# Two-layer graph attention on one core: the first layer's mask moves wholly to TensorE and its code conversion wholly to GpSimd

**Profiler page.** How to read it: one execution, slowest core, us unless ns; L and a number is a source line. 1 busy time by engine, 2 the same in 40 slices (tenths; PEclk the granted TensorE clock), 3 DMA queues, 4 the chain that set the end, 5 groups by cost and what they waited for, 6 DMA issues and landing times.

```text
span 1267.3 us, 24437 instructions
## 1 busy us (share of the span) xinstructions
PE 1040.4 (82%) x7719; PEld 735.8 (58%) x7719; DVE 1084.2 (86%) x1986; ACT 875.5 (69%) x1155; POOL 338.1 (27%) x43
## 2 busy tenths in 40 slices
PE   1477867868768778688687696899999999999998
PEld 0255645645555556455455574477777777777776
DVE  6989999998998998999989985778888888888886
ACT  3476655645646556556456485899999999999996
POOL 4266354453453543544534500000000000000000
PEclk9798888888988888888889797699999999999999
DMA  6345242342432423423324101112222122222210
GB/s 209 116 183 199 114 186 100 139 159 99 164 133 99 182 116 120 178 99 144 154 99 170 63 34 68 68 69 93 83 72 70 70 100 75 71 70 74 100 40 10
DMA packets 23864, 139.26 MB, mean 110 GB/s; under 512 B 3088, under 2 KB 11408, under 8 KB 11536
## 3 DMA queue, kind: packets, MB, share of 16 engines
q1 hardware_dynamic: 23824, 138.75, 29.5%
HBM read 103.09 MB, written 35.65 MB: 109 GB/s over the span
## 4 chain that ended last, share of the span: by engine, by line
PE 58%; DVE 22%; issue 9%; ACT 5%; DVEq 1%; ACTq 0%
PE tp L430 16%; PE ov L445 15%; DVE product L700 15%; PE ov L447 8%; PE zp L421 8%; PE zp L419 6%; DVE pT_lo L820 2%; ACT prob L608 2%; DVE prob L802 2%; ACT pT_hi L614 2%; PE zp L415 2%; PE zp L416 2%; PE zp L417 2%; DVE steep L791 1%; DVE hcat L760 1%
## 5 line engine op out<-in xcount | busy, mean ns | idle before, releaser
L614 ACT ACTIVATE pT_hi<-tp 128x512 f16<-128x512 f32 x512 | 305.6, 597 | 334.8 <-PE tp L430 323.7
L820 DVE TENSOR_TENSOR pT_lo<-tp,pT_hi 128x512 f16<-128x512 f32 x512 | 382.9, 748 | 150.6 <-ACT pT_hi L614 146.0
L430 PE MATMUL tp<-ident,prob 128*128 128x128 f32 x2048 | 333.3, 289 | 153.8 <-DVE pT_lo L820 153.7
L350 POOL TENSOR_SCALAR code<-adj_in 128x3072 bf16<-128x3072 int32 x32 | 336.8, 10524 | 386.9 <-DVE steep L791 333.6
L445 PE MATMUL ov<-hcat,pT_hi 128*128 128x257 f16 x2048 | 404.9, 289 | 4.0 <-DVE pT_lo L820 3.7
L447 PE MATMUL ov<-hcat,pT_lo 128*128 128x129 f16 x2048 | 387.4, 228 | 0.0
L430 PEld LDWEIGHTS tp<-ident,prob 128*128 128x128 f32 x2048 | 248.8, 149 | 201.9 <-DVE pT_lo L820 145.5
L802 DVE CUSTOM_DVE_ANT_0 prob<-zp,steep,sscale 128x1024 f32<-128x1024 f32 x256 | 326.1, 1274 | 3.7 <-ACT steep L602 2.9
L608 ACT ACTIVATE prob<-prob,negmax 128x1024 f32<-128x1024 f32 x256 | 291.9, 1140 | 2.0 <-DVE negmax L809 2.0
L445 PEld LDWEIGHTS ov<-hcat,pT_hi 128*128 128x128 f16 x2048 | 209.2, 102 | 40.8 <-DVE pT_lo L820 6.0
L447 PEld LDWEIGHTS ov<-hcat,pT_lo 128*128 128x128 f16 x2048 | 212.0, 103 | 4.4
(11 more groups left out here) (99 smaller groups left out, 491.5 us busy)
## 6 DMA issues: line engine op xcount, KB each, us to landing
adj_in<-in_adj_dram SPq DMA_DIRECT2D x32, 2048.0 KB, 9.1
codes_kept<-code SPq DMA_DIRECT2D x32, 1024.0 KB, 4.8
code<-codes_kept SPq DMA_DIRECT2D x32, 1024.0 KB, 4.8
xs<-in_x_dram SPq DMA_DIRECT2D x4, 512.0 KB, 8.0
out_dram<-res SPq DMA_DIRECT2D x32, 64.0 KB, 1.6
w0all<-in_L_gnn_W_dram SPq DMA_DIRECT2D x1, 256.0 KB, 4.1
w1s<-in_L_gnn_W_dram SPq DMA_DIRECT2D x1, 64.0 KB, 8.0
bias<-in_L_gnn_b_dram SPq DMA_DIRECT2D x1, 2.0 KB, 4.8
```

Of the source, the lines that this page charges most:

```text
L350: nc.gpsimd.tensor_scalar(code[h][:, QW:N], adj_in[h][:, QW:N], 1, -1, ALU.subtract, ALU.max).then_inc(L[0].codes, 1)
L430: mm = nc.tensor.transpose(tp[c][:, b * P:(b + 1) * P], prob[h][:, at:at + P], ident[:, :])
L614: nc.scalar.activation(pT_hi[m % RING][:, :], tp[c][:, :], ACT.Copy).then_inc(S.hi, 1)
L820: nc.vector.tensor_tensor(pT_lo[m % RING][:, :], tp[c][:, :], pT_hi[m % RING][:, :], ALU.subtract).then_inc(S.lo, 1)
```

**Timings so far.**

| what | value |
|---|---|
| median of 3 runs | 1273.35 us (1270.21 to 1277.92) |
| span of the profiled execution | 1267.3 us |
| PE busy | 1040.4 us (82%) |
| DVE busy | 1084.2 us (86%) |
| ACT busy | 875.5 us (69%) |
| POOL busy | 338.1 us (27%) |

**Reference program.**

```python
h = jnp.maximum(_layernorm(x, axis=-1), 0.0)           # x: 4096 x 128, float32
x = x + _L0_gnn_ref(h, adj, L0_gnn_W, L0_gnn_b)        # adj: 4096 x 4096, int32, random zeros and ones here
h = jnp.maximum(_layernorm(x, axis=-1), 0.0)
x = x + _L1_gnn_ref(h, adj, L1_gnn_W, L1_gnn_a)

# layer 0, for every kind k of W (4 x 128):
e = einsum('knd,md->knm', h[None] * W[:, None, :], h) + b[:, None, None]
e = leaky_relu(e, 0.2)
alpha = where(adj == 1, e[0], -9e15)                   # adj == 2, 3, 4 take e[1], e[2], e[3]
return softmax(alpha, axis=-1) @ h
# layer 1:
h = input @ W
e = leaky_relu((h @ a1)[:, None] + (h @ a2)[None, :], 0.2)
return elu(softmax(where(adj > 0, e, -9e15), axis=1) @ h)
```

**Patch.** In quarters 0 and 2 of layer 0, VectorE added `code * 2^53` to the steep part; now TensorE adds the mask there too, with the same `far` matmul as in quarters 1 and 3. Quarter 0 of the codes was converted by VectorE; now GpSimd converts all 4096 columns in one instruction. The semaphores `masked` and `codes_first` go, and with them GpSimd's wait for the last mask addition of tile i-2. Layer 1 is not changed.

```diff
-ADDED = (0, 2)
@@ GpSimd
                 wait(pool, L[0].z, (i - 1) * QUARTERS)
-                wait(pool, L[0].masked, (i - 1) * len(ADDED))
                 wait(pool, L[0].kept[h], i_over_2 * 16)
                 settle(pool, spare)
-                nc.gpsimd.tensor_scalar(code[h][:, QW:N], adj_in[h][:, QW:N], 1, -1, ALU.subtract, ALU.max).then_inc(L[0].codes, 1)
+                nc.gpsimd.tensor_scalar(code[h][:, :], adj_in[h][:, :], 1, -1, ALU.subtract, ALU.max).then_inc(L[0].codes, 1)
@@ TensorE, logits(i, h, q)
-                    by_pe = l == 1 or q not in ADDED
-                    if l == 0 and by_pe:
+                    if l == 0:
                         pe.wait_ge(S.codes, i + 1)
...
-                            mm = nc.tensor.matmul(dst, g_lo, hT_hi[:, cols], start=False, stop=not by_pe)
+                            nc.tensor.matmul(dst, g_lo, hT_hi[:, cols], start=False, stop=False)
                         else:
                             nc.tensor.matmul(dst, t_pick[0:3, :], t_rows[0:3, cols], start=True, stop=False)
-                        if by_pe:
-                            mm = nc.tensor.matmul(dst, far[:, :], code[h][:, cols], start=False, stop=True)
+                        mm = nc.tensor.matmul(dst, far[:, :], code[h][:, cols], start=False, stop=True)
@@ VectorE
-                def add_mask(i, h, q):
-
-                    cols = slice(q * QW, (q + 1) * QW)
-                    dve.wait_ge(S.steep, i * QUARTERS + q + 1)
-                    dve.wait_ge(S.codes if q else S.codes_first, i + 1)
-                    nc.vector.scalar_tensor_tensor(steep[q % 2][:, :], code[h][:, cols], -NEG, steep[q % 2][:, :],
-                                                   ALU.mult, ALU.add).then_inc(S.masked, 1)
...
                 def logits(i, h, q):
 
                     dve.wait_ge(S.steep, i * QUARTERS + q + 1)
-                    if l == 0 and q in ADDED:
-                        dve.wait_ge(S.masked, i * len(ADDED) + ADDED.index(q) + 1)
...
-                def first_codes(i, h):
-
-                    dve.wait_ge(S.adj[h], ((i - h) // 2 + 1) * 16 if isinstance(i, int) else (i - h) * 8 + 16)
-
-                    wait(dve, S.masked, (i - 2) * len(ADDED) + 1)
-                    wait(dve, S.kept[h], (i - h) * 8)
-                    nc.vector.tensor_scalar(code[h][:, 0:QW], adj_in[h][:, 0:QW], 1, -1,
-                                            ALU.subtract, ALU.max).then_inc(S.codes_first, 1)
...
-                        if l == 0 and there(i) and q in ADDED:
-                            add_mask(i, h, q)
...
-                        if l == 0 and there(i + 1) and q == 1:
-                            first_codes(i + 1, 1 - h)
```

More of the change, by code:

```diff
@@ L62, in two_layer_graph_attention @@
     LOOPS = (T - 2 - PEELED) // 2
-    assert D == P and T % 2 == 0 and LOOPS > 0 and ADDED[0] == 0
+    assert D == P and T % 2 == 0 and LOOPS > 0
     with ExitStack() as ctx:
@@ L164, in __init__ @@
                 self.t_kept_a, self.t_kept_v = sem(f"t_kept_a_{n}"), sem(f"t_kept_v_{n}")
-                self.masked = sem(f"masked_{n}")
-                self.codes_first, self.codes = sem(f"codes_first_{n}"), sem(f"codes_{n}")
+                self.codes = sem(f"codes_{n}")
                 self.z, self.bias_ready, self.steep = sem(f"z_{n}"), sem(f"bias_ready_{n}"), sem(f"steep_{n}")
@@ L267, in load_adj @@
                 wait(sp, L[0].codes, i - 1)
-                wait(sp, L[0].codes_first, i - 1)
                 sp.dma_start(adj_in[h][:, :], adj[bass.ds(i * P, P), :]).then_inc(L[0].adj[h], 16)
@@ L272, in keep_codes @@
                 sp.wait_ge(L[0].codes, i + 1)
-                sp.wait_ge(L[0].codes_first, i + 1)
                 sp.dma_start(codes_kept[bass.ds(i * P, P), :], code[h][:, :]).then_inc(L[0].kept[h], 16)
@@ L894, in stage @@
                             make_parts(k)
-                            if k == 2:
-                                first_codes(0, 0)
                     for q in range(QUARTERS):
```

**Predicted.** It took layer 0's stages to be set by VectorE's hold behind GpSimd's conversion: 3.2 - 0.3 + 0.9 - 1.2, about 2.6 us, in 27 stages gives 70 us; 1273 + 70 - 8 is about 1335 us, range 1290 to 1375.

**After the run.** Run time went up by 8.4%.

The changed kernel takes 1381.5 us (median of 4 runs, 1379.77 to 1382.88) against 1271.78 us for the kernel before in the same measurement: ratio 1.0844, 95% interval 1.0801 to 1.0886. It is slower by 110 us, and lies 6.5 us above the top of the predicted range, 1375 us.

What follows compares the result with a forecast made beforehand.

Steps and rivals of the forecast that it cites:

- a hold of VectorE behind GpSimd's conversion: Layer 0: VectorE's product (6.57 us) and copy of u wait for GpSimd's conversion; the hold ends about 3 us later per stage.
- the credit for VectorE's freed time: Layer 0 stage: of 3.1 us taken from VectorE, 1.2 us counted as gained on the path, the rest partly idle already.
- the earlier start of the conversion: Layer 0 stage: GpSimd's conversion starts at most some 0.3 us earlier, at the end of the fourth quarter's logits.
- The conversion's term: Layer 0 stage: GpSimd's conversion grows from 10.5 to about 14.0 us; entered in the sum as 3.2 - 0.3 us.
- The matmuls' term: Layer 0 stage: TensorE's four more matmuls of 0.40 us, pipelined at about half of that, add near 0.9 us.
- the 27 stages of the sum: Layer 0 stages where conversion and products meet: about 2.6 us more in each, 70 us in all.
- The early part: First three stages of layer 0, without product: only mask additions are held there; losing them gives some 8 us back.
- The strongest way to the other side: Layer 0: each stage wins 0.6 us, time about 1250 us; chance of faster 0.12.

**Why the prediction was wrong.**

**What was right.** The prediction said that a stage of layer 0 is set by a hold of VectorE behind GpSimd's conversion, that a conversion longer by a third lengthens the hold, and that this costs more than the removed work gives. The direction and the cause stood; the size did not. It put the time at 1335 us, at most 1375; the kernel took 1381.5 us.

**The main cause.** It is the time for which one GpSimd instruction keeps VectorE's `product` (two tensors in SBUF) from running. Of the 110 us, 107 lie in 26 stages of layer 0, which grew from 23.16 to 27.27 us, by 4.11 us each. With the whole-row conversion alone, the mask left on VectorE, a stage grew by 3.25 us, and with the mask moved alone by 0.74 us. That the whole-row conversion alone took 1381.01 us, as long as the changed kernel, is in part chance: 21 us of it come from the first stages, where it also held a mask addition, which the changed kernel no longer has. With the changed kernel's conversion cut into four instructions and nothing else changed, it took 1058.83 us, although GpSimd then worked 14.40 us per stage instead of 13.97: so neither GpSimd's total work nor late codes are the cost. (No time was taken of the kernel before with its conversion cut.) In the changed kernel's timeline (start us, duration us, [idle before]) one reads it off:

```profile
357.42 13.97 POOL L344 TENSOR_SCALAR code<-adj_in 128x4096 bf16<-128x4096 int32 x1 [13.37 <-PE zp L413]
358.06 10.88 DVE L692 CUSTOM_DVE_ANT_0 product<-one_u,v 128x128 f32<-128x128 f32 x1
369.61 1.11 PE L422 MATMUL tp<-ident,prob 128*128 128x128 f32 x4 [8.52 <-DVE pT_lo L802]
```

A product of 0.28 us takes 10.88, every low half (`pT_lo`) behind it waits in VectorE's order, and TensorE stands 8.52 us for them. Before the change the same product took 6.57 us and TensorE stood 5.55 us. The Trainium skill, in "SBUF — State Buffer", section "SBUF: two separate sides", says that GpSimd and VectorE share one pair of ports, as an exclusive lock and not as shared bandwidth, and that VectorE instructions in a 2-port mode, or with two SBUF inputs while GpSimd's instruction reads SBUF, contend for it. The traces agree for the product (10.88 us instead of 0.28) and for the mask addition (up to 7.13 us instead of 1.22). The same sentence says that the pair is held for the whole instruction; here the product got through 2.73 us before the conversion's end, in the kernel before and after, and there the measurement decides. That the ports are what holds it is the skill's account; the runs show only which instructions are held, and for how long.

**The step that failed first: the credit for VectorE's freed time.** Of 3.1 us of work taken from VectorE per stage the sum counted 1.2 us on the path, and 0.3 us more for the earlier start of the conversion. With no engine adding the mask of quarters 0 and 2 the stage was 22.73 us against 23.16 before, so taking away the two mask additions, 2.44 us of work, gave 0.43 us, the earlier start included. Taking away VectorE's own conversion, 0.68 us, gave 0.20 us: with the longer conversion alone the stage grew by 3.25 us where GpSimd's instruction grew by 3.45. That is 0.63 us in all against the 1.5 us counted, the largest of the three misses. VectorE's idle time shows where the rest went: its wait for ScalarE's high halves in 150 us of layer 0 rose from 13.1 to 23.6 us. While the hold set the stage here, most of the work removed from VectorE outside the hold became idle time.

**The conversion's term.** It was put at 3.2 us, less 0.3 for its earlier start, 2.9 us in all. The growth that the prediction itself gives, from 10.5 to about 14.0 us, is 3.5 us and not 3.2, so 0.3 us was lost in the sum. The conversion measured 13.97 us against 10.52, 3.45 us, and with the conversion alone the stage grew by 3.25 us. No credit of 0.3 for the earlier start shows by itself: it lengthened the product's hold by 0.86 us more than the conversion grew. With the mask moved alone the product's 6.57 us became 7.43 us while the conversion stayed at 10.52.

**The matmuls' term.** It was 0.9 us; with and without the four matmuls the stage was 23.90 and 22.73 us, 1.17 us. In the stage shown above the four run at the full clock: they start at 359.85, 360.71, 379.27 and 380.13 us, in stretches of granted clock 1.00, and the next matmul starts 0.22 us after one of them, so that by themselves they take an estimated 0.9 us. The other 0.3 us was not separated. Part of it may be the clock. Behind a hold TensorE runs at the lower of its two levels, 1.2 GHz instead of 2.4: four transposes took 0.60 us at 358.76 us, where the granted clock was 1.00, and 1.11 us at 369.61 us, after 8.52 us of standing, where it was 0.50. The Trainium skill says in "TensorE: Matmul & The Clock Gate", section "Part 1: The HAM clock gate (the "warmup" mystery)", that how busy the engine has been sets the clock. The trace agrees: TensorE stood from 361.1 us on, and the granted clock was 1.00 before 365 us and 0.50 from 366 to 375 us. Summed over 26 stages TensorE worked at the lower level for 5.8 us a stage with the four matmuls and for 4.4 us without them. A longer wait by itself did not add to that time: it was 4.8 us a stage in the kernel before and 4.7 us with the longer conversion alone.

Together: forecast 3.2 - 0.3 + 0.9 - 1.2 = 2.6 us a stage, measured 4.11. By runs, 3.25 for the conversion and 0.74 for the mask make 3.99. Over the 27 stages of the sum the miss of 1.5 us is 41 us of the 46 by which the forecast fell short. The early part, below, is 7 us more, and the kernel before took 1.6 us less in this measurement than the 1273.35 us from which the forecast started: 41 + 7 - 1.6 is the 46.

**The early part.** The sum gave back 8 us because mask additions were held in the first three stages. From the start to GpSimd's sixth conversion (113.17 us before, 112.47 after) only 0.7 us came back. The three stages did win 4.1 us, but the first of them began 3.4 us later (67.78 against 64.38). The cause lies in the start of the program: VectorE's `nmr<-mv,rstd` is held by GpSimd's first conversion and its `hcat<-hs,hcat` by the second. Both have two SBUF inputs. Timeline of the start, kernel before, then after:

```profile
19.77 1.63 DVE L714 BATCH_NORM_STATS2 stat<-xs 128x6 f32<-128x128 f32 x8
22.68 4.32 DVE L725 SCALAR_TENSOR_TENSOR nmr<-mv,rstd 128x8 f32<-128x8 f32 x1
29.89 8.29 DVE L734 TENSOR_TENSOR hcat<-hs,hcat 128x512 f16<-128x512 f32 x1
```

```profile
19.82 1.63 DVE L706 BATCH_NORM_STATS2 stat<-xs 128x6 f32<-128x128 f32 x8
22.73 7.64 DVE L717 SCALAR_TENSOR_TENSOR nmr<-mv,rstd 128x8 f32<-128x8 f32 x1
33.25 11.74 DVE L726 TENSOR_TENSOR hcat<-hs,hcat 128x512 f16<-128x512 f32 x1
```

Both start from the same point at 19.8 us. `nmr` takes 3.3 us longer, so `hcat` begins 3.4 us later, and it takes 3.45 us longer, which is the growth of one conversion again. Of these 6.8 us, 4.8 are left at VectorE's first `prob` (56.86 us against 52.04), ahead of which it no longer converts codes nor adds a mask, and 3.4 at GpSimd's next conversion; how the last 1.4 us were absorbed was not followed up.

**The strongest way to the other side** supposed that all of VectorE's 3.1 us count, that the hold grows by 2.5 us only, and that the matmuls fit into TensorE's idle time. None of the three held: the conversion grew by 3.45 us, 3.1 us of VectorE's work gave 0.63, and the matmuls cost 1.17.

**What stays open.** With the held instructions moved to another place in the stage the changed kernel took 1209.66 us and the kernel before 1175.42 us, and each had a small hold left (`one_u` in the first, 1.73 instead of 0.28 us; a mask addition in the second, 2.3 to 3.4 instead of 1.22 us in the 150 us looked at). What the change would cost or gain with no hold at all was not measured: the mask on VectorE was not tried with a split conversion.

**What to carry to other kernels.**

When a VectorE instruction of 0.3 us shows a duration of several microseconds, look at what GpSimd runs across it. Here the length of one GpSimd instruction, not its total work, decided how long VectorE was kept out, so giving GpSimd more columns in one instruction can cost more than it takes off VectorE. Ask first whether the long instruction can be cut (here four pieces of 3.6 us instead of one of 13.97 us took the changed kernel from 1381.5 to 1058.8 us) or run where no VectorE instruction needs what it holds. And give work removed from an engine little credit while a hold on the same engine sets the stage.

**What the runs showed of the hardware that was not expected.**

- The product got through 2.73 us before the end of a single GpSimd conversion, for 3072 columns (10.52 us) and for 4096 (13.97 us). So did the other held instructions with two SBUF inputs: the mask addition of 7.05 us (behind a conversion that ended at 85.28 us it got going at 82.55), and `hcat` at the start of the kernel before (at 37.49 us, with the conversions over at 40.22). In the split conversion the product began 0.90 us after the start of a piece of 3.6 us, 2.7 us before its end.
- The copy of `u`, one SBUF input, took 1.99 us behind a conversion of 3072 or 4096 columns and ended within 0.1 us of its end. In the split conversion it took 0.21 us, 1.71 us into a piece of 3.6 us. A cast of `hcat`, one SBUF input too, was issued there 0.2 us into a piece, early in the program, and took 1.13 us instead of 0.42, so it got going 0.9 us into the piece, as the product did. So "held to the end of the GpSimd instruction" fits the long conversions and not the pieces; what separates the two was not found.
- Cutting a conversion of 13.97 us into four instructions made it 14.40 us, 0.43 us more, or 0.14 us for each added instruction.
- A VectorE instruction with one input in PSUM and one in SBUF was not held: `prob<-zp,steep` took 1.27 to 1.29 us in all these traces, inside a conversion and outside.
